# AdaLN attention and mixture kernel on 8 cores: SyncE waits for the SA columns before it issues Wkv and the loads behind it

### What is the reference?

```python
mod = (silu(c) @ wmod).reshape(B, 6, 1, 256)
sa, ca, ga, sb, cb, gb = (mod[:, i] for i in range(6))
...
h = layernorm(x) * (1 + ca) + sa
x = x + ga * attn(h)        # attn: layernorm * g_norm; q = xn @ Wq (16 heads of 128),
                            # k, v = xn @ Wkv (one head); l2norm of q and k, softmax, @ Wout, layernorm * g_out
h = layernorm(x) * (1 + cb) + sb
x = x + gb * ffn(h)         # relu(h @ W_up) @ W_down + (sum of the top-2 softmax) * (h @ W_expert)
```

### Which lines change?

SyncE's program gets one wait, after the issue of Wq of group 0 and ahead of the issue of Wkv. The semaphore `sa_in` is the one that the landing of SA raises to 16. As SyncE issues in order, Wkv, Wq of groups 1 to 3 and all later loads stand behind the wait. No transfer, size or order is changed, and no other engine's program.

```diff
             sp.dma_start(wmod_sb[:, :, SA, :], wmod_v[:, :, SA, :]).then_inc(sa_in, 16)
             load_x0(1)
             load_wq(0)
+
+            sp.wait_ge(sa_in, 16)
             sp.dma_start(wkv_in[:, :, :], wkv.rearrange("(c p) n -> p c n", p=P)).then_inc(wkv_got, 16)
             load_wq(1)
             load_wq(2)
```

### Where does the old version spend its time?

One profiled execution on the slowest core, in us unless ns is written; L12 is line 12 of the kernel. 1 busy time (PEld: TensorE's weight loads), 2 busy tenths in 40 slices (PEclk: granted clock), 3 DMA queues, 4 the chain that ended last, 5 costly groups with the idle time before them and its releaser, 6 DMA issues.

```text
span 145.0 us, 2505 instructions; the slowest of 8 cores (143.8 to 145.0 us)
## 1 busy us (share of the span) xinstructions
PE 135.3 (93%) x714; PEld 108.6 (75%) x714; DVE 117.3 (81%) x282; ACT 112.5 (78%) x273; POOL 47.1 (32%) x40
## 2 busy tenths in 40 slices
PE   7666988999999999999999999999999999999892
PEld 7522644678688888888788888888888888988681
DVE  1549988696999999999689899797879888873963
ACT  4114889999999779999889988988989797841530
POOL 2000009959402302599293130121230359000030
DMA  4799200886785000500000000000000000100012
GB/s 62 173 243 290 101 2 12 220 227 248 223 141 179 0 5 1 145 0 5 5 0 0 0 0 0 5 0 0 2 0 0 0 9 0 36 0 5 0 36 72
DMA packets 7449, 8.86 MB, mean 61 GB/s; under 512 B 998, under 2 KB 5772, under 8 KB 7436
## 3 DMA queue, kind: packets, MB, share of 16 engines
q1 hardware_dynamic: 7004, 8.63, 21.8%
q10 hardware_dynamic: 432, 0.07, 0.3%
HBM read 8.17 MB, written 0.53 MB: 60 GB/s over the span
## 4 chain that ended last, share of the span: by engine, by line
PE 82%; DMA 5%; DVE 4%; ACT 3%; issue 2%; SPq 1%; DVEq 0%
PE ps_out L509 6%; PE ps_sim L455 5%; PE ps_o L493 5%; PE ps_sim L458 5%; PE ps_t L436 5%; PE ps_o L494 5%; PE ps_sim L456 5%; PE ps_o L497 5%; DMA xin<-x 5%; PE ps_q L314 4%; PE ps_q L315 4%; PE ps_q L316 4%; PE ps_out L527 4%; PE ps_out L523 4%; PE ps_out L522 4%; PE ps_q L414 3%
## 5 line engine op out<-in xcount | busy, mean ns | idle before, releaser
L1679 POOL TENSOR_TENSOR p_l<-pr,p_h 128x512 fp32r<-128x512 f32 x15 | 19.5, 1297 | 53.3 <-ACT p_h L879 53.3
L1679 POOL TENSOR_TENSOR wq_l<-w_in,wq_h 128x1024 fp32r<-128x1024 f32 x4 | 9.5, 2392 | 20.0 <-DVE k_l L1139 20.0
L455 PE MATMUL ps_sim<-q_h,k_h 128*128 128x512 f32 x32 | 13.3, 417 | 0.0
L1315 DVE TENSOR_REDUCE qsum<-sq 128x4 f32<-128x512 f32 x16 | 10.9, 683 | 2.9 <-ACT sq L848 2.6
L1320 DVE TENSOR_TENSOR qn<-ps_q,rq 128x512 f32<-128x512 f32 x15 | 10.3, 687 | 3.3 <-ACT rq L858 3.2
L1344 DVE TENSOR_TENSOR ps_s<-ps_sim,pr 128x512 f32<-128x512 f32 x15 | 10.4, 695 | 3.1 <-ACT ps_sim L871 1.7
L458 PE MATMUL ps_sim<-q_l,k_h 128*128 128x512 f32 x32 | 12.7, 397 | 0.0
L493 PE MATMUL ps_o<-p_h,v_h 128*128 128x512 f32 x30 | 12.6, 421 | 0.0
L456 PE MATMUL ps_sim<-q_h,k_l 128*128 128x512 f32 x32 | 12.6, 393 | 0.0
L494 PE MATMUL ps_o<-p_h,v_l 128*128 128x512 f32 x30 | 11.8, 394 | 0.0
L522 PE MATMUL ps_out<-wo_h,o_h 128*128 128x256 f32 x44 | 11.4, 293 | 0.0
(11 more groups left out here) (246 smaller groups left out, 392.3 us busy)
## 6 DMA issues: line engine op xcount, KB each, us to landing
w_in<-wq SPq DMA_DIRECT2D x4, 512.0 KB, 10.8
w_in<-wo SPq DMA_DIRECT2D x4, 512.0 KB, 4.6
wmod_sb<-wmod SPq DMA_DIRECT2D x1, 1024.0 KB, 8.8
wmod_sb<-wmod SPq DMA_DIRECT2D x2, 256.0 KB, 6.1
gates<-late_rows SPq DMA_DIRECT2D x2, 256.0 KB, 3.8
out<-mlp SPq DMA_DIRECT2D x3, 128.0 KB, 1.7
xin<-x SPq DMA_DIRECT2D x2, 128.0 KB, 4.5
wkv_in<-wkv SPq DMA_DIRECT2D x1, 256.0 KB, 8.4
```

Source lines behind the costliest of these rows:

```text
L455: pe.matmul(ps_sim[c][:, :], k_h[:, b, key], q_h[:, :], start=True, stop=False)
L1315: dve.tensor_reduce(qsum[:, :], sq[:, :, :], AXIS.X, ALU.add).then_inc(qsum_done, 1)
L1679: return pool.tensor_tensor(o, a, b, ALU.subtract)
```

### How fast was the old version?

| what | value |
|---|---|
| time, median of 3 runs | 147.69 us (147.6 to 147.81) |
| time of the profiled execution | 146.82 us |
| its span, slowest core | 145.0 us (143.8 to 145.0) |
| PE / DVE / ACT / POOL busy | 93% / 81% / 78% / 32% |
| share of the last chain: PE / DMA / DVE / ACT / issue | 82% / 5% / 4% / 3% / 2% |
| HBM read / written | 8.17 MB / 0.53 MB |

### What was expected?

The prediction took the kernel to be bound by transfers where the change acts. It summed 147.69 - 0.65 = 147.05 us, with both later waits off the path, and a range of 146.4 to 147.9 us.

### Did it help?

The kernel now needs 0.62% more time.

Executions of the kernel before took 147.66 us (median of 4, 147.6 to 147.81). The two executions of the changed kernel that are compared took 148.53 and 148.66 us; the ratio is 1.0062, with a 95% interval of 1.0038 to 1.0086. On a second chip, with 10 executions of the changed kernel against 28 of the kernel before, the ratio was 1.0017 (0.9987 to 1.0047). Left out of all comparisons are executions with cores at a granted clock near 0.83 (four of the six of the changed kernel here) and those over 1.5% above the fastest of their kernel (seven of the kernel before on the second chip, whose median is 147.86 us with them and 147.69 without, against 147.83 for the changed kernel). Of the profiled execution of the changed kernel cores 0 and 1 are shown, both at full clock.

What follows compares the result with a forecast made beforehand.

Steps and rivals of the forecast that it cites:

- the gain: Start of the kernel: 150 to 200 kB less shared traffic, 0.6 to 0.8 us at 243 GB/s, entered as 0.65 us.
- everything hang on these two: Start: all later work follows x of tile 1 landing at 9.19 us and TensorE starting on SA at 8.92 us.
- the chain runs through x of tile 1: Start: the chain of dependent steps passes through the landing of x of tile 1, from 2.55 to 9.19 us.
- a head start reaches the end: After the first products: later work is one dependent chain, so most of the head start was expected to reach the end.
- 600 kB that had run ahead of SA's landing: Before 8.92 us: about 600 kB of loads queued later than SA had shared the engines, of 1,258 kB moved.
- 150 to 200 kB of it: Before SA's landing: estimated traffic of Wkv and Wq of group 1, worth 0.6 to 0.8 us at 243 GB/s.
- Both waits stay off the path: Wkv lands at 12.5 to 13 us, Wq of group 1 by 14.5, before their products at about 14.0 and 15.9.
- the way to the other side: Wkv and Wq of group 1 land near 15 and 17 us, TensorE waits, 148.2 us; chance of slower 0.15.

### Why was the prediction wrong?

**The main cause.** The time is that of the slowest of eight cores, and the wait made the middle core shorter without making the slowest one shorter. Over 10 executions on the second chip the median core at full clock took 144.05 us against 144.40 before, and the slowest core took 146.06 us in the mean against 145.79. In the two compared executions on the first chip the slowest cores took 146.7 us at a mean granted clock of 0.988 and 146.9 us at 0.977, while the cores at full clock took 143.2 to 144.5 us.

Two kinds of slow core were found. One has a lowered clock. Such a core, traced in a kernel with the same loads and two more VectorE operations ahead of the first products (mean clock 0.988), had one stretch at half clock (1.2 GHz) behind TensorE's gaps in the first 12 us, in which the first product with Wq took 3.46 us in place of 1.96. With three extra products in those gaps, the share of such cores fell from 30 of 224 to 1 of 88 with the loads of before, and to 0 of 80 with the changed loads. The times came to 0.9966 (0.9931 to 1.0001) and 0.996 (0.9925 to 0.9996) of before. So the lowered clock is not what hid the gain, as far as these runs can tell: with the clock held up, the slowest core took 145.17 us with the changed loads and 145.25 with those of before, though the middle core was again 0.3 us shorter. The other kind is a core at full clock whose loads land late; it comes below.

**The chain of the slowest core was taken for the kernel's.** The prediction read that SA's product starts at 8.92 us and x of tile 1 lands at 9.19 us, and let everything hang on these two. That was the slowest core of one execution. The other seven started SA's product at 7.06 to 7.81 us; the first and the last of them, cores 7 and 2:

```profile
7.06 1.13 PE L333 MATMUL ps_sim<-wmod_sb,c_wide 128*128 128x256 f32 x4 [0.29 <-DMA wmod_sb<-wmod]
```

```profile
7.81 1.13 PE L333 MATMUL ps_sim<-wmod_sb,c_wide 128*128 128x256 f32 x4 [0.75 <-DMA wmod_sb<-wmod]
```

It was a straggler's row, and which core straggles differs from one execution to the next. That the chain runs through x of tile 1 held for seven of the eight cores (core 4 waited for Wq of group 0). That a head start reaches the end held too: the changed kernel's core 0 ran the product with Wq of group 1 at 14.55 us and the slowest core before at 16.57, and their spans are 143.1 and 145.0 us.

**The gain was sized too large.** The prediction counted 600 kB that had run ahead of SA's landing, gave 150 to 200 kB of it to Wkv and Wq of group 1, and made 0.65 us of that. No row gives this share: x of tile 1 and Wq of group 0, which stay in front of the wait, are 655 kB and could account for all of the 600. The middle of the eight cores started SA's product at 7.53 us before and at 7.39 and 7.59 us in the two profiled executions after. The Trainium skill, "DMA: Bandwidth & Descriptors", section "Two DMAs through the same engine are not ordered", says that the descriptors of one queue of an engine start in order but are pipelined; if so, loads behind SA take little from it, and the 0.1 us either way in these traces agree. The chain of the middle cores runs through x of tile 1, and VectorE began on it at 8.12 us before (middle of eight) and at 7.71 and 8.03 us after. What was gained was smaller than forecast, and only on the middle core: its span at full clock over ten executions was 144.05 us against 144.40, or 0.35 us of the 0.65.

**"Both waits stay off the path" failed on some cores.** The prediction let Wkv land at 12.5 to 13 us and Wq of group 1 by 14.5, some 5.8 us after its issue. On well-served cores neither product waited; on core 0 Wkv landed at 11.5 us. Where SA came late, at 8.18 us in one profiled execution and 9.11 us in the other, everything behind the wait was issued later by as much, and Wq of group 1 needed 8.0 and 8.4 us more: it landed at 16.66 and 17.89 us, and TensorE waited 0.8 and 1.1 us for it. These cores, at full clock, took 145.2 and 146.5 us. On none of the eight cores traced before did that product wait. The change so ties a core's later loads to its latest early one. The prediction had named this as the way to the other side, at 148.2 us, and gave slower a chance of 0.15; it needs one core of eight only. In the three executions of the changed kernel on the second chip without a lowered core the time was 147.83 to 148.26 us, against 146.35 to 147.64 us in eight such of the kernel before.

**The clock was not in the sum.** The profiled execution before had a clock of 1.0 on all cores but one at 0.998. Of 28 other executions of that kernel, 20 had at least one lowered core; these took 147.90 us in the mean, the other 8 took 146.79 us. The 147.6 to 147.8 us that were to be beaten look like executions with such a core; their cores were not recorded. The change did not make such cores more frequent (10 of 80 against 30 of 224). A later start of the chain with the same loads did: 14 of 48.

**What stays open.** The recorded 1.0062 rests on two executions. Ten on a second chip gave 1.0017, with an interval that includes 1. So the gain that was forecast is absent on both, but that the change makes the kernel slower rests on the first chip alone. Why its slowest cores took 146.7 and 146.9 us there, where the changed kernel's lowered cores on the second chip had a median of 145.8 us, was not traced. That both stragglers exist is shown in traces; how often each of them sets the time is only counted, from 10 executions, in 5 of which the slowest core was at full clock. Nor is it shown that the late Wq of group 1 is what keeps the slowest core from gaining. With the gaps filled and only Wq of groups 2 and 3 held back, no traced core waited for it, yet the slowest core took 145.21 us in the mean, against 145.17 with all of them held back. The two times with the clock held up were taken on different chips, and each has an interval of about 0.35% to either side, so a gain of up to the forecast 0.4% is made unlikely by them and not ruled out.

### What carries over to other kernels?

When a time is the slowest of eight cores, read the same row on all eight before pricing a load's landing, and ask what the change does to the worst of them. A wait that puts later loads behind an earlier landing can make a late core later. And look whether the slowest core's granted clock is whole: three real products in TensorE's early gaps came with 0.3 to 0.5% here, in three kernels, where the change of the loads alone brought nothing measurable.

### What did the runs show of the hardware?

Before the clock was halved on the traced core, TensorE idled for 2.00 and 0.80 us and was busy for 0.44 us of the 2 us before 12 us; another core, of the kernel before, was busy for the same 0.44 us of that stretch and kept its full clock (1.00). A mean clock of 0.988 over the span, which looks like nothing, stood for a core of about 146 us where the others took 144.4. A held-back 512 KB load took from 8.0 to 8.5 us to land on four cores, although the wait leaves fewer loads in flight ahead of it. On core 1 of the changed kernel the traffic was 72 GB/s from 8 to 10 us, 116 from 10 to 12, 139 from 12 to 14, 232 from 14 to 16, and 387 at 16 to 18 us. What held it low was not traced.
